# Moving function-table loads, block-diagonal pieces and state fading among the chunks of a recurrent-attention kernel

**Trace summary.** The page is one execution under the profiler, slowest core; times in us unless marked ns, Lnnn a source line. Parts: engine busy times, 40 slices in busy tenths (PEclk is TensorE's granted clock), DMA queues, the critical chain, the costliest instruction groups (busy, mean ns, idle before and its releaser), DMA issues.

```text
span 1528.1 us, 32995 instructions; the slowest of 8 cores (1510.9 to 1528.1 us)
## 1 busy us (share of the span) xinstructions
PE 1102.6 (72%) x9872; PEld 569.1 (37%) x9872; DVE 913.4 (60%) x2404; ACT 851.8 (56%) x2355; POOL 948.0 (62%) x881
## 2 busy tenths in 40 slices
PE   0488778887888217788777777787778777777862
PEld 0144434443444204343343333443434334343420
DVE  1356576657555013546767776776776776777552
ACT  0165545555665215546767766766766676675532
POOL 7113533453313284567788898898898889889322
PEclk9799999999999555668999998988999999999666
DMA  9975544454453878555777777677586686765100
GB/s 155 181 187 155 178 146 138 137 177 133 143 175 119 193 182 161 123 111 142 157 166 161 162 181 158 137 186 165 131 196 154 159 177 163 163 152 136 36 27 28
DMA packets 196230, 226.51 MB, mean 148 GB/s; under 512 B 88115, under 2 KB 108883, under 8 KB 196058
## 3 DMA queue, kind: packets, MB, share of 16 engines
q1 hardware_dynamic: 188106, 211.78, 55.8%
q0 software_dynamic: 7952, 12.62, 5.4%
HBM read 168.46 MB, written 63.96 MB: 152 GB/s over the span
## 4 chain that ended last, share of the span: by engine, by line
PE 33%; DVE 24%; ACT 12%; issue 11%; SPq 10%; POOL 5%; DMA 4%; another core or an unknown queue 1%; DVEq 0%; POOLq 0%; ACTq 0%
PE bank L765 6%; PE bank L1036 6%; PE bank L944 6%; SPq L425 4%; DVE p_ L1641 3%; DVE p_ L1651 3%; DMA w_v<-Wv 3%; PE bank L907 3%; ACT sgm L1297 2%; PE bank L934 2%; DVE p_ L1645 2%; DVE bank L1647 2%; PE bank L967 2%; ACT utc L1265 2%; DVE sm L1659 2%
## 5 line engine op out<-in xcount | busy, mean ns | idle before, releaser
L1641 DVE TENSOR_TENSOR p_<-tx_,bank 128x128 f32<-128x128 f32 x256 | 71.8, 281 | 241.6 <-PE bank L944 168.0
L594 POOL TENSOR_TENSOR kd_<-kh_,gneg_ 128x1024 f32<-128x1024 bf16 x16 | 30.4, 1902 | 289.5 <-PE bank L791 175.8
L944 PE MATMUL bank<-bd,utc 64*64 64x64 f32 (+3 forms) x1280 | 141.0, 297 | 92.3 <-ACT utc L1265 50.9
L1289 ACT ACTIVATE bd<-ad,hm 128x96 f32<-128x96 f32 (+1 forms) x512 | 183.5, 419 | 25.4 <-DMA sqk<-qm_ 25.4
L693 POOL TENSOR_TENSOR pd<-are,tx_ 128x512 f32<-128x512 f32 (+2 forms) x96 | 155.3, 1618 | 0.0
L944 PEld LDWEIGHTS bank<-bd,utc 128*64 128x64 f32 (+1 forms) x1280 | 78.8, 151 | 200.2 <-issue 198.3
L1265 ACT COPY utc<-bank 64x128 f32<-64x128 f32 x224 | 58.0, 259 | 162.3 <-PE bank L934 161.9
L934 PE MATMUL bank<-idf,u_ 128*64 128x128 f32 x224 | 68.1, 304 | 99.2 <-DVE u_ L1654 86.0
L1275 ACT COPY u_<-bank 128x32 f32<-128x32 f32 x224 | 41.1, 184 | 136.4 <-DVE p_ L1651 133.0
L1036 PE MATMUL bank<-wo_,ct 128*128 128x512 bf16 x256 | 104.0, 474 | 1.5 <-ACT ct L1319 1.5
L699 POOL TENSOR_TENSOR tx_<-tx_,pd 128x256 f32<-128x256 f32 x96 | 92.2, 961 | 13.8
(11 more groups left out here) (197 smaller groups left out, 2951.1 us busy)
## 6 DMA issues: line engine op xcount, KB each, us to landing
are<-sdc SPq DMA_DIRECT2D x64, 1024.0 KB, 13.7
x_<-x SPq DMA_DIRECT2D x16, 512.0 KB, 6.2
sk<-k_ SPq DMA_DIRECT2D x32, 256.0 KB, 4.9
skt<-kt_ SPq DMA_DIRECT2D x16, 512.0 KB, 3.0
sqt<-qt_ SPq DMA_DIRECT2D x16, 512.0 KB, 3.6
sa<-am_ SPq DMA_DIRECT2D x16, 512.0 KB, 4.7
sqk<-qm_ SPq DMA_DIRECT2D x32, 256.0 KB, 5.0
lkt<-skt SPq DMA_DIRECT2D x32, 256.0 KB, 15.2
```

The lines of the kernel that those rows point to most:

```text
L944: mm = e.matmul(r[h2 * 64:(h2 + 1) * 64, :, lo * 8:hi * 8], s_utc[0:k1, u0 + h2 * 64:u0 + (h2 + 1) * 64], bd[:, h2, :, (lo - 1) * 8:(hi - ...
L1289: block = e.activation(out=bd[:, :, hp], in_=ad, func=AF.Copy, scale=s_hm[:, hp:hp + 1])
L1641: first = e.tensor_tensor(p1, sq4(t3, 0), row4(r3[:, :, 0:4]), ALU.mult)
```

**Old kernel.**

| what | value |
|---|---|
| time, median of 3 | 1531.63 us (1530.8 to 1532.32) |
| profiled execution, its own time | 1529.62 us |
| its span, slowest core | 1528.1 us (cores 1510.9 to 1528.1) |
| busy: TensorE matmul / VectorE / ScalarE / GpSimd | 1102.6 / 913.4 / 851.8 / 948.0 us |
| chain that ended last, by engine | PE 33%, DVE 24%, ACT 12%, issue 11%, SPq 10% |
| ACT function-table loads behind line 1366 / 1376 | 16 / 16, 1.283 us each |

**Computes.**

```python
def step(S, inp):                       # one token; S is 64x64 for each head
    k_t, q_t, v_t, beta_t, a_t = inp
    S = S * a_t[..., None, None]
    kv_mem = jnp.einsum('bhd,bhde->bhe', k_t, S)
    delta = (v_t - kv_mem) * beta_t
    S = S + k_t[..., :, None] * delta[..., None, :]
    y_t = jnp.einsum('bhd,bhde->bhe', q_t, S)
    return (S, y_t)
...
_, ys = jax.lax.scan(step, S0, (k, q, v, beta, alpha))
ctx = _rmsnorm(ys, norm_w) * jax.nn.silu(gate)
attn = ctx.reshape(b, l, D_OUT) @ Wo.T + bo
x = x + _layernorm(attn)
xq, xs = _mx_quantize(_layernorm(x)); wq, ws = _mx_quantize(weight)
x = x + _layernorm((xq * xs) @ (wq * ws).T + bias)
```

**Change tried.** The Silu and Ln table loads move from the end of slots 3 and 5 to directly behind `evict_u`, ahead of the block-diagonal pieces. The pieces of even windows are dealt out anew: chunks 3, 4 and 5 have none, chunks 0, 2, 6 and 7 have more, and two pieces of the second half are written at the end of the odd window before. The odd windows' fading goes from eight ScalarE operations in chunk 7 to two VectorE operations behind the solve of chunk 1; the even windows' stays where it was.

```diff
 
 
 
-        BLOCKS = (((0, 2), (2, 2), (2, 3), (3, 8), (0, 1), (1, 3), (3, 3), (3, 8)),
+        BLOCKS = (((2, 5), (5, 5), (5, 8), (8, 8), (0, 0), (0, 0), (0, 1), (1, 8)),
                   ((0, 3), (3, 6), (6, 8), (8, 8), (0, 2), (2, 2), (2, 4), (4, 8)))
 
         def rstd(src, lo, names, key):
@@ -1361,9 +1361,6 @@
                 e.activation(out=s_xq[:], in_=s_xr[:, (p2 % 2) * D:(p2 % 2 + 1) * D], func=AF.Identity,
                              scale=s_sm[:, 94:95], bias=s_sm[:, 95:96]).then_inc(*tick("xnf", p2))
             if q < NPAIR:
-                if slot == 3:
-
-                    e.activation(out=s_sm[:, 216:217], in_=s_eps[:, 0:1], func=AF.Silu)
                 if slot == 4:
                     if q > 0:
                         e.wait_ge(*at("ctx", q - 1))
@@ -1371,9 +1368,6 @@
                         e.wait_ge(*at("gf", (q, oh)))
                         e.activation(out=s_gs[:, oh * 512:(oh + 1) * 512], in_=P_PO[oh][:], func=AF.Silu
                                      ).then_inc(*tick("gs", (q, oh)))
-                if slot == 5:
-
-                    e.activation(out=s_sm[:, 216:217], in_=s_eps[:, 0:1], func=AF.Ln)
             if q >= 3:
                 if slot == 6:
                     e.wait_ge(*at("gnm", q - 3))
@@ -1400,6 +1394,7 @@
                     e.copy(s_ff[:, 0:512], P_PO[0][:]).then_inc(*tick("ffr", (q - 2, 0)))
 
         expand(0, 0, 0, NP)
+        expand(0, 1, 0, 2)
         for w in range(NW):
             q = w // 2
             for c in range(NC):
@@ -1413,17 +1408,26 @@
                     evict_u(w, c)
                 else:
                     if w + 1 < NW:
-                        e.wait_ge(*(at("snew", (w, 1)) if w else at("zero", "all")))
-                        fade(w, 0)
+                        if w % 2 == 0:
+                            e.wait_ge(*(at("snew", (w, 1)) if w else at("zero", "all")))
+                            fade(w, 0)
                     if w > 0:
                         e.wait_ge(*at("yq", w - 1))
                     e.wait_ge(*at("ut0", w))
                     e.copy(s_utk[:, 0:256], P_UT[:, 0:256]).then_inc(*tick("utk0", w))
-                    if w + 1 < NW:
+                    if w % 2 == 0:
                         fade(w, 1)
+                if q < NPAIR and slot == 3:
+
+                    e.activation(out=s_sm[:, 216:217], in_=s_eps[:, 0:1], func=AF.Silu)
+                if q < NPAIR and slot == 5:
+
+                    e.activation(out=s_sm[:, 216:217], in_=s_eps[:, 0:1], func=AF.Ln)
                 half = 1 if c < 4 else 0
                 if half or w + 1 < NW:
                     expand(w if half else w + 1, half, *BLOCKS[w % 2][c])
+                if slot == 15 and w + 1 < NW:
+                    expand(w + 1, 1, 0, 2)
                 post(q, slot)
         for q in range(NPAIR, NPAIR + 3):
             for slot in range(16):
@@ -1762,10 +1766,16 @@
                         for rnd, bank in ((0, P_UT), (1, P_SU)):
                             s_new, s_old = (x.rearrange("p (n r e) -> p n r e", n=4, r=2)[:, :, rnd] for x in (
                                 s_s[:, (1 - b) * 512:(2 - b) * 512], s_sgm[:]))
-                            e.wait_ge(*at("sg", (w, rnd)))
+                            e.wait_ge(*at("sgv" if b else "sg", (w, rnd)))
                             e.wait_ge(*at("su", (w, rnd)))
                             e.tensor_tensor(s_new, s_old, bank[:, 0:256].rearrange("p (n e) -> p n e", n=4),
                                             ALU.add).then_inc(*tick("snew", (w + 1, rnd)))
+                if b * 8 + c == 9 and w + 1 < NW:
+                    for rnd in range(2):
+                        gone, state = (x.rearrange("p (n r e) -> p n r e", n=4, r=2)[:, :, rnd] for x in (
+                            s_sgm[:], s_s[:, 512:1024]))
+                        gend = s_gend[:, w * 8:w * 8 + 8].rearrange("p (n r) -> p n r", r=2)[:, :, rnd]
+                        e.tensor_tensor(gone, state, bh(gend), ALU.mult).then_inc(*tick("sgv", (w, rnd)))
                 post(q, b * 8 + c)
         for q in range(NPAIR, NPAIR + 3):
```

More of the change, by code:

```diff
@@ L101 @@
     "ute", "ua", "uh", "xb0", "xb1", "utk0", "ysq", "yrs", "cte", "wor", "ors", "ao", "frs", "xnf", "xde", "ffr", "grs", "bo2", "gs",
-    "u", "ja", "rd", "sg", "utk1", "snew", "yss", "y0", "y1", "ctx", "ost", "onm", "fst", "fnm", "am", "mg", "amx", "xd",
+    "u", "ja", "rd", "sg", "sgv", "utk1", "snew", "yss", "y0", "y1", "ctx", "ost", "onm", "fst", "fnm", "am", "mg", "amx", "xd",
     "gst", "gnm",
```

**Forecast.** The second stage was taken as bound by the serial chain through the chunks (VectorE, TensorE, ScalarE, TensorE); 1.6 us saved in each of 16 pairs, 26 us, less 2 us, took 1531.6 to 1508 us, range 1500 to 1521.

**After the run.** Change in run time: +0.54%.

The changed kernel took 1541.57 us (median; 1534.15 to 1562.03), the kernel before, run beside it, 1532.51 us (1528.0 to 1549.92). The ratio is 1.0054, with a 95% interval of 1.0029 to 1.0079: slower by about half a per cent, where 1508 us was forecast.

The account below looks back on a forecast made before the run.

Parts of the forecast that it names:

- the sum: Second stage: 1.6 us saved in each of 16 pairs, 26 us, less 2 us, taking 1531.6 to 1508 us.
- the local savings: Waits for ScalarE's copy `keep_half` in each pair: 1.0 us saved in slot 3 and 0.6 us in slot 5.
- Slot 3: `keep_half` of chunk 4 starts late behind five pieces and a table load; without the pieces VectorE releases it, 1.0 us saved.
- Slot 5: The copy starts late behind two pieces (0.85 us) and the other table load; it becomes VectorE's again, 0.6 us saved.
- The step from a late copy to the end: ScalarE is on the second stage's chain only where late `keep_half` delays TensorE's turn; ending that saves 1.6 us a pair.
- 2 us off its sum: Taken off the 26 us because TensorE's interleaved products or GpSimd may end some waits instead.
- The fading: Before the state's sum: nothing gained; VectorE's two operations, about 0.75 us, fall into its wait for TensorE behind chunk 1.
- The way to a slower kernel that I had named: Six moved pieces and two VectorE operations land on the chain, 2.8 us against 1.6 saved: 1551 us; chance of slower 0.03.

**Why the prediction was wrong.**

The prediction was 1508 us, 24 us below the kernel before; measured were 1541.57 us against 1532.51, a ratio of 1.0054 (1.0029 to 1.0079).

A slot is one of the 16 chunk steps of a pair of windows; a fall is a change of TensorE's granted clock from 2.4 to 1.2 GHz; a light stretch is one in which TensorE has little to do. Slot times are means over 120 pairs where nothing else is said.

**Main cause of the slower kernel: TensorE's clock, which the sum left out.** The sum priced every step at one speed of TensorE and had no term for a change of its clock. With the change a core spent 229 instead of 191 us at 1.2 GHz in the second stage (behind its first pair of windows), and the stage took 5.3 us more (means of eight cores). When unused TensorE products were put into every light stretch of both kernels, the time at 1.2 GHz fell to 40 and 49 us, and the same change made the kernel faster, 1508.5 against 1517.3 us, instead of slower; the stage was then shorter by 6.6 us. The difference between +5.3 and -6.6 us, 12 us, is what went with the clock. The loads and pieces moved alone, with the fading left on ScalarE, show it too: without the extra products they took 1538.41 us at 230 us of half clock, with them 1505.11 us at 50 us. A second estimate gives somewhat less: among the eight cores of the kernel after, the one with 161 us at 1.2 GHz took 821.2 us for the stage, one with 258 us took 847.5, which is 0.27 us for each us at half clock, as is the slope through all eight; in the kernel before that slope is 0.18. The 38 us more of it then make 7 to 10 us. The metric sees more than this mean: it takes the slowest core, and in the two profiled executions the cores' spans lay 17 us apart before (1510.9 to 1528.1) and 32 us after (1506.6 to 1538.7).

The Trainium skill, "TensorE: Matmul & The Clock Gate", Part 1 (The HAM clock gate), says that the clock has two states, 1.2 and 2.4 GHz, and that activity releases the gate while idleness closes it. The trace agrees in part: added work in every light stretch raised the mean granted clock from about 0.86 to 0.92, and the time fell although TensorE had more to do. But seven more products a pair in two slots alone raised the changed kernel's time at 1.2 GHz from 229 to 283 us, and falls followed slots in which TensorE was busy 4.88 of 6.10 us.

**How the miss divides.** For the 15 pairs of that stage the local savings were forecast at 1.6 us each, 24 us; measured were 5.3 us lost, a miss of 29 us. Of these, 12 us went with the clock. At the raised clock, with the extra products in both kernels, the moved table loads and block-diagonal pieces without the moved fading gained 12.5 us (stage 815.9 to 803.4 us), 11.5 less than forecast, and the fading took 5.9 us of that back (803.4 to 809.3). So the clock turned the sign, but over half of the miss lies in the chain: at a nearly equal clock, too, only 6.6 of the forecast 24 us came. That the changed kernel with the extra products came to 1508.5 us, the forecast figure, is chance: the kernel to compare it with took 1517.3 us.

**Slot 3 (the Silu load stood behind five pieces; forecast 1.0 us saved by taking them away): right.** At 2.4 GHz slot 3 fell from 4.16 to 2.67 us and slot 2, which took two of the pieces, rose from 2.85 to 3.28: 1.06 us net. With the extra products, and without the fading, the net was 0.96 us.

**Slot 5 (the Ln load stood behind two pieces; forecast 0.6 us saved): the wait went, the size was too high.** ScalarE's copy of the first half, `keep_half`, started 0.59 us after VectorE's product before and 0.03 us after it now. But with the extra products in both kernels, at a nearly equal clock, slot 5 fell by 0.49 us and slot 6 took 0.13 us of it back: 0.36 us net.

**The step from a late copy to the end: wrong.** I took the late `keep_half` as the only thing that held TensorE's turn of the chunk. In slot 4 TensorE's own in-order queue (a gate product and eight query products) was right behind it: the result was ready at 803.15 and was turned at 803.67. Slot 4 grew by 0.4 to 0.5 us. The forecast took 2 us off its sum for the whole of such things; this one alone costs 0.42 us in each pair, 6 to 7 us in all. With it, the loads and pieces are worth about 0.8 us a pair at a nearly equal clock, not 1.6.

**The fading (forecast 0): the main reading was right, a cost was missed.** The wait of 0.70 us ahead of the state's sum stayed when ScalarE's fades were gone; its releaser is now TensorE. But VectorE's new operations take 828 to 843 ns each in the kernels without the extra products, not the 375 ns (half of the 0.75 us of two state sums) that I took for them. With the fading put in alone slot 9, in which they run, stayed at 2.69 us at 2.4 GHz; in the changed kernel it was 2.83, with the extra products 2.69 again. The residual sum of slot 14, though, grew with them from 1803 to 2007 ns, and slot 14 by 0.25 us, in the kernels with the extra products. The Trainium skill, "SBUF — State Buffer", "Who interferes with whom", says that a VectorE instruction with two inputs in SBUF contends with a GpSimd instruction that reads SBUF. The traces agree for the residual sum, which has two inputs in SBUF: in the kernels with the extra products it took 1212 to 1226 ns where GpSimd ran nothing beside it, and elsewhere 1932 ns without and 2309 ns with the fading on VectorE (medians). The fading also has two inputs in SBUF and took 416 to 1074 ns; the state's sum, with one of its inputs in PSUM, keeps to 411 to 423 ns. Why the fading in slot 9 makes the residual sum of slot 14 meet GpSimd for longer, no run isolated. Put in alone the fading made the kernel slower by 0.93% (0.57 to 1.29%) and the stage by 12.5 us, with 223 instead of 191 us at 1.2 GHz. At the raised clock it costs 5.9 us of the stage. So about half of its harm came with the clock.

**The way to a slower kernel that I had named: not what happened.** It let six moved pieces (2.0 us; at the 0.3 us a piece that I had read, they are 1.8) and the two VectorE operations (0.75 us) all land on the chain. With the extra products the slots that took pieces, apart from slots 2 and 6, hardly changed: slots 0 and 1 together 6.02 and 5.99 us, slots 7 and 8 together 8.38 and 8.41, slot 15 5.51 and 5.51.

**What stays open.** Why the same light stretch is followed by a fall in one pair and not in the next. In slots 10 and 11 TensorE is busy 4.88 of 6.10 us in both kernels, yet a fall in slot 12 follows in 42 of 120 pairs before and in 104 after; seven extra products there removed it and, in the changed kernel, raised the falls in slots 3 and 7. So the amount of work in these two slots doesn't decide it alone, and a part that leaves slots 3 to 6 alone, the fading by itself, changes it too (77 of 120). That it hangs on when a pair comes round, and so on the length of a pair, is only argued. The extra products also shift when the engines meet, so the 12 us may hold a part that isn't the clock's.

**What to carry to other kernels.**

Where the granted clock of TensorE is below one in a stage that runs as a chain, time taken out of another engine's wait isn't yet time won: compare the time at 1.2 GHz before and after, step by step, since here it cost nearly nothing in some slots and much in others, and judge a change at an equal clock, for example with unused products in the light stretches of both kernels. Filling a single light stretch can make things worse; filling all of them made this kernel faster by 1.3% before the change (1539.31 to 1517.30 us) and by 2.1% with it (1541.57 to 1508.50 us). And where one engine's lateness is removed, look at what the next engine's queue holds ahead of the released instruction; here that took back a quarter of the forecast gain.

**What the runs showed of the hardware that I had not expected.**

- Moving work about on ScalarE and to VectorE, with the same 9872 TensorE products, raised TensorE's time at 1.2 GHz from 191 to 229 us a core.
- Seven unused products of 128x512 a pair, in slots 11 and 12 alone, removed the falls there (104 to 1) but raised the time at 1.2 GHz from 229 to 283 us and the kernel's time to 1562.34 us; twenty a pair, in all light stretches, brought it down to 49 us and the time to 1508.5 us.
- An f32 product of two 128x256 operands in SBUF took VectorE 416 to 1074 ns in one kernel (median 945), while the sum of the same shape with one operand in PSUM took 411 to 423 ns.
- Where the time at 1.2 GHz stood mattered: in the kernel before, slots 5 and 6 took 7.45 us a pair with 6.02 us of it at 1.2 GHz and 7.25 us with 0.06 us, while slots 7 to 9 took 12.67 us with 5.21 us of it and 11.07 us with none.
- The residual sum of 128x1024 f32 on VectorE took 1212 to 1227 ns when GpSimd ran nothing beside it, and up to 2619 ns beside a GpSimd product.
